# Products that nobody reads, issued on TensorE where it waits in the first and the last batch of a decoder layer

### What does this kernel compute?

```python
def reference(x, ctx, ...):
    # self-attention, causal, one k and v head
    qkv = x @ w_attn
    att = softmax(where(causal, q @ k.T * scale, -inf)); y = (att @ v) @ w_proj
    x = layernorm(x + y)
    # cross-attention on ctx, q and k RMS-normalised by head
    q = rmsnorm(x @ Wq, q_gamma); k, v = split(ctx @ Wkv); k = rmsnorm(k, k_gamma)
    x = layernorm(x + softmax(q @ k.T * scale) @ v @ Wproj)
    # feed-forward with weights of +1 and -1
    w = (weights >= 0) * 2 - 1
    return layernorm(x + clip((x @ w.T) * scale + bias, -100, 100))
```

### What does the change do?

The method keep_busy(n) issues n matmuls of 128x128 bf16 weights (select) with 512 columns (causal, repeated) into the output bank, and no one reads the result. Calls of it are placed: ahead of the first projection (8), ahead of the first batch's self maxima (10) and each of their tiles (1); and for the last batch alone ahead of the second half of the cross maxima's tiles (1 each), the transpose of the maxima (4), the first cross score chunk (11) and each later one (1), the cross output projection (2), the transposes of x2 (16) and the feed-forward product (2). Ahead of the first projection TensorE now also waits for the constants, and ahead of cross maxima tile 8 of the last batch for the output bank to be free.

```diff
+LOAD_WAIT, START_WAIT, MAX_WAIT, ROWS_WAIT, NORM_WAIT, COPY_WAIT = 8, 10, 4, 11, 16, 2
...
         def _(pe):
+            def keep_busy(n):
+
+                for _ in range(n):
+                    pe.matmul(out_banks[0][:, :], select[:, :, :].rearrange("p h q -> p (h q)"),
+                              causal[:, :].unsqueeze(1).to_broadcast([P, 512 // QB, QB]), start=True, stop=True,
+                              skip_group_check=True)
+
...
                 if u == 0:
                     if b == 0:
                         pe.wait_ge(const_set, 6)
+                        keep_busy(START_WAIT)
                     pe.wait_ge(signal["qS_stacked"], done(b, "qS_stacked"))
                     pe.wait_ge(signal["kS_low"], done(b, "kS_low"))
                 w = Use("maxS", u, b)
                 if w.n:
                     pe.wait_ge(w.drained, w.n)
+                if b == 0:
+                    keep_busy(1)
...
                 w = Use("maxX", u, b)
                 if w.n:
                     pe.wait_ge(w.drained, w.n)
+                if b == B - 1 and u >= 8:
+                    if u == 8:
+                        out_free(b, "X", 0)
+                    keep_busy(1)
...
             def turn_max(tag, units):
                 def emit(b, k):
+                    if tag == "X" and b == B - 1:
+                        keep_busy(MAX_WAIT)
...
             def qkX(b, c):
+                if b == B - 1:
+                    keep_busy(ROWS_WAIT if c == 0 else 1)
...
                 def step(b, k):
                     if b == 0:
                         pe.wait_ge(loaded, n_loaded)
+                    if tag == "X" and b == B - 1:
+                        keep_busy(COPY_WAIT)
                     source = Use("t2" + tag, 0, b)
...
             def x2T_(b, k):
+                if b == B - 1:
+                    keep_busy(NORM_WAIT)
                 pe.wait_ge(signal["x2"], done(b, "x2"))
...
             def ffn(b, k):
                 if b == 0:
                     pe.wait_ge(ffn_set, 1)
+                if b == B - 1:
+                    keep_busy(COPY_WAIT)
                 source = Use("x2T", 0, b)
...
+            pe.wait_ge(const_set, 6)
+            keep_busy(LOAD_WAIT)
             pe.wait_ge(wa_in, 32)
```

### What does the profiler show before the change?

How to read it: one execution, slowest core, us unless ns; L and a number is a source line. 1 busy time by engine, 2 the same in 40 slices (tenths; PEclk the granted TensorE clock), 3 DMA queues, 4 the chain that set the end, 5 groups by cost and what they waited for, 6 DMA issues and landing times. The chain is left out here.

```text
span 703.1 us, 15837 instructions
## 1 busy us (share of the span) xinstructions
PE 645.2 (92%) x5488; PEld 450.0 (64%) x5488; DVE 539.3 (77%) x1160; ACT 435.8 (62%) x849; POOL 336.6 (48%) x306
## 2 busy tenths in 40 slices
PE   4789799999999999999999999999999999978682
PEld 3455466676768677776767676777767676545241
DVE  2463788878888988898988889888989898675814
ACT  2426386767768585857677685858576767645240
POOL 3216472644637372736445373727364555625101
PEclk9899999999999999999999999999999999998775
DMA  5043333332323233333323232333323231303000
GB/s 157 8 145 91 90 93 92 92 92 67 90 78 90 76 92 105 93 107 92 107 72 89 78 90 72 94 105 93 107 77 106 78 92 47 107 2 105 1 16 30
DMA packets 64511, 58.31 MB, mean 83 GB/s; under 512 B 9136, under 2 KB 64176, under 8 KB 64432
## 3 DMA queue, kind: packets, MB, share of 16 engines
q1 hardware_dynamic: 64432, 57.31, 29.1%
HBM read 14.81 MB, written 4.19 MB: 27 GB/s over the span
## 5 line engine op out<-in xcount | busy, mean ns | idle before, releaser
L854 DVE TENSOR_REDUCE peakX<-work 128x2 f32<-128x512 f32 x256 | 158.3, 682 | 9.3 <-PE work L446 9.2
L1077 POOL TENSOR_SCALAR_AFFINE_SELECT ptS<-ptS 128x512 f32<-128x512 f32 (+1 forms) x96 | 80.4, 844 | 145.7 <-ACT ptS L711 143.6
L719 ACT ACTIVATE ptX<-score 128x512 f32<-128x512 f32 x256 | 138.1, 620 | 12.1 <-PE score L488 11.0
L842 DVE TENSOR_REDUCE peakS<-work 128x2 f32<-128x512 f32 (+3 forms) x176 | 104.0, 634 | 14.6 <-PE work L432 14.6
L711 ACT ACTIVATE ptS<-score 128x512 f32<-128x512 f32 x192 | 103.0, 604 | 19.5 <-PE score L475 16.6
L488 PE MATMUL score<-qaX,kaX 98*128 98x256 bf16 x512 | 93.8, 287 | 11.1 <-DMA qaX<-negX 9.3
L1107 POOL TENSOR_SCALAR ve<-mv 128x2 f32<-128x2 f32 x48 | 15.7, 327 | 172.2 <-DVE mv L950 172.2
L446 PE MATMUL work<-kaX,qaX 96*128 96x256 bf16 x512 | 89.5, 273 | 5.1 <-DMA qaX<-q_parts 2.7
L1091 POOL TENSOR_TENSOR k_rsq<-k_msq,halfpow 128x32 f32<-128x32 f32 x16 | 87.2, 5451 | 2.6 <-POOL k_msq L1086 0.4
L1091 POOL TENSOR_TENSOR q_rsq<-q_msq,halfpow 128x32 f32<-128x32 f32 x16 | 86.9, 5431 | 2.3
L446 PEld LDWEIGHTS work<-kaX,qaX 96*128 96x128 bf16 x512 | 46.1, 97 | 52.1 <-issue 15.4
(11 more groups left out here) (115 smaller groups left out, 1196.4 us busy)
## 6 DMA issues: line engine op xcount, KB each, us to landing
qaS<-partS SPq DMA_DIRECT2D x96, 128.0 KB, 2.4
kaX<-k_parts SPq DMA_DIRECT2D x96, 128.0 KB, 2.4
qaX<-q_parts SPq DMA_DIRECT2D x96, 128.0 KB, 2.4
xT<-in_xT SPq DMA_DIRECT2D x16, 256.0 KB, 3.1
ctxT<-in_ctxT SPq DMA_DIRECT2D x16, 256.0 KB, 3.0
x_res<-in_x SPq DMA_DIRECT2D x16, 256.0 KB, 3.0
out<-x SPq DMA_DIRECT2D x16, 256.0 KB, 2.3
wkvx<-in_wkv SPq DMA_DIRECT2D x1, 512.0 KB, 6.6
```

Source lines behind the costliest of these rows:

```text
L719: act.activation(ptX[:, kt, h:h + 2, :].rearrange("p h q -> p (h q)"), score_of(b, "X", c)[:, :], ACT.Exp, scale=SCALE).then_inc(signal["e ...
L842: dve.tensor_reduce(peak["S"][:, 0:HC * BLOCKS].rearrange("p (x i) -> p i x", i=BLOCKS)[:, i, x:x + n], w[:, 0:n * keys].rearrange("p (j k ...
L854: dve.tensor_reduce(top[:, t, h:h + 2], w[:, :].rearrange("p (h k) -> p h k", h=2), AX.X, ALU.max).then_inc(w.drained, 1)
L1077: pool.affine_select(out=pt, in_=pt, compare_op=ALU.is_ge, fill=0.0, base=0, pattern=[[0, pairs], [QB, BLOCKS // 2], [0, DC], [1, QB]], ch ...
```

### What were the times without the change?

| what | value |
|---|---|
| time, median of 3 | 703.37 us (702.85 to 705.15) |
| profiled execution: time, span | 704.78 us, 703.1 us |
| busy share: TensorE, VectorE, ScalarE, GpSimd | 92%, 77%, 62%, 48% |
| granted clock by slice, 40 slices, tenths of full speed | 9899999999999999999999999999999999998775 |
| granted clock at 660 to 672, 672 to 676, 676 to 680, 684 to 700 us | 0.50, 0.83, 1.00, 0.50 |
| TensorE idle ahead of its first product | 6.41 us |
| TensorE idle ahead of the first self maxima | 3.18 us, ended by the DMA qaS<-partS |
| TensorE idle ahead of the last cross scores | 3.22 us, ended by the DMA qaX<-negX |
| VectorE's reduction of a self maxima tile, mean | 634 ns |

### Did it help?

New time over old: 0.9888, so faster.

The changed kernel took 696.76 us (median of 6 runs, 693.41 to 698.87) against 703.11 us before: ratio 0.9888, 95% interval 0.9860 to 0.9916, so 7.9 us (5.9 to 9.8) faster by the ratio and 6.35 by the medians. The profiled execution took 695.47 us, with a span of 693.8 us.

The account below looks back on a forecast made before the run. TensorE, 92% busy at nearly full clock in steady state, is untouched there; gains come where one batch runs alone. Start 1.9 plus end 4.4 make 6.3 us, less 0.6, from 703.11: 697.6 us, range 695.2 to 701.2.

Parts of the forecast that it names:

- The end, forecast 4.4 us: Last batch's chain after the last cross maxima: holding TensorE's clock up there saves 4.4 us in all.
- the first output product: In the end: 2.67 us at the lower clock against 1.93 for the second, so 0.7 us saved.
- the cross projection: In the end: 2.85 us at the lower clock against 1.89 at full clock, so 0.9 us saved.
- the feed-forward product: In the end: 3.79 us at the lower clock against 1.89 at full clock, so 1.9 us saved.
- the small pieces: In the end: three small pieces, including the transposes and the first score, save about 0.9 us, estimated by halving.
- The price of the products in the end: At most 0.27 us each: 11 fill 3.0 of a 3.22 us wait, 16 fill 4.3 of 4.46; they just fit.
- The way named for the other side: Clock falls anyway; 11 and 16 products overrun their waits by up to 2.7 and 4.1 us, near 708; slower 0.05.
- One group sized from the trace: The 16 products between cross projection and transposes of x2: they fill 4.3 us of the 4.46 us wait.
- The start, forecast 1.9 us by a faster first projection: First batch's query projection: eight products ahead lift the clock before the weights land, 3.78 us towards 1.89, saving 1.9.
- The products ahead of and between the tiles of the self maxima: First batch's self maxima are bound by VectorE, 0.63 us a tile, so products between them give and cost nothing.
- A term without a row: 0.6 us taken off the forecast gain for a stretch where the clock falls anyway.

### Why was the prediction right, and where its steps were not?

The forecast was 697.6 us with a range of 695.2 to 701.2; the kernel took 696.76. The main cause of the outcome is the one named for the end: the added products keep TensorE's granted clock at 1.00 where it had fallen to 0.50, and the stretch from the last cross maxima's transpose to the end takes 38.34 us instead of 42.75. It makes a little more than half: with the products of the last batch alone the kernel took 699.27 us against 703.40 (ratio 0.9944). The rest, with the products of the first batch alone, is 699.78 us (ratio 0.9953), and there the reason given covers less than a quarter (0.55 us in the profile of the changed kernel). That the start's share did not fall short of its forecast is luck: what the forecast did not have brought the rest and more.

**The end, forecast 4.4 us: right.** From the last cross maxima's transpose to the end the kernel took 42.75 us before and 38.34 after, 4.41 less. The pieces: the first output product 0.76 (forecast 0.7), the cross projection 0.84 (0.9), the feed-forward product 1.78 (1.9), and the small pieces 1.04 (0.9), of which the transposes of x2 are 0.46, the maxima's transpose 0.15 and the cross scores 0.43. They sum to 4.42. That it is the clock, and not the order of the work or an added wait, is shown by the same products at the same places with 64 columns instead of 512: the granted clock was 0.50 from 656 to 660 and from 684 to 688 us, the feed-forward product took 3.79 us, and the end 42.57. That every term came out is owed to the one profile from which the forecast had them. In four more kernels that do not hold the clock in the end, the first output product took 1.91 to 3.32 us, the cross projection 2.01 to 3.69 and the feed-forward product 3.52 to 3.79; only the length of the whole, 41.96 to 42.57 us, is steady.

**The price of the products in the end: right.** They were forecast to fit into the waits by at most 0.27 us each, and took about 0.22; 0.85 us of the wait ahead of the cross scores and 1.02 ahead of the transposes of x2 are left over. The way named for the other side, overrun at a low clock, did not come up, since the clock never fell there.

**One group sized from the trace was worth less than it seems.** Without the 16 products ahead of the transposes of x2 the end took 39.72 us, 1.4 more than with them (one profile). TensorE was idle for 4.48 us ahead of the transposes, and yet the granted clock was 1.00 from 678 to 682 us; it was 0.57 from 682 to 686, within the feed-forward product, which took 3.42 us, and the transposes kept their 0.67. So work behind a wait is not all at the lower clock.

**The start, forecast 1.9 us by a faster first projection: more was saved (3.3 us), and most of it otherwise.** The step that failed is that eight products ahead lift the clock before the weights land. They themselves followed each other by 0.43 us, at the lower clock; the clock rose only within the projection, which went from 3.78 to 3.23 us, 0.55 instead of 1.9. In two more kernels with the same start it took 3.18 and 2.18 us: the moment at which the clock rises differs. The Trainium skill, page "TensorE: Matmul & The Clock Gate", section "What's actually happening", says that the number of cold matmuls varies between runs of one kernel with the clock gate's phase at its start; these three numbers agree. All in all the first self maxima were transposed at 22.3 to 23.2 us in the four kernels with the first batch's products, and at 24.1 to 24.7 in three without them (the kernel before, the one with the last batch's products alone, and the one with 29 products of 16 columns ahead of the first projection), 1.5 us on the mean; a kernel with 128 such products, at 26.10 us, is left out of this, as a code load more falls beside its first stacking.

**The products ahead of and between the tiles of the self maxima were forecast to give and cost nothing, since VectorE sets the pace there. It does, but they gave something.** From the first tile to the transpose the kernel took 7.39 us before and 7.28 after (15.93 to 23.21). VectorE's eleven reductions run back to back but for one wait behind the third, where TensorE has the second batch's key and value projection; the wait went from 0.64 to 0.51 us. In the four kernels with these products the granted clock stayed at 1.00 there, that projection took 1.08 us, and the stretch took 6.72 to 7.28 us; in the four without, the clock fell to 0.50 within it, the projection took 1.59 to 2.02, and the stretch 7.39 to 8.56. The kernel before has the shortest of these four, so its profile shows only 0.1 us of it; a part of the start's gain is the clock of this stretch and not of the first projection. The products have a cost, too: with 64 columns instead of 512, at the same full clock, VectorE has no such wait and the stretch takes 6.72 us (16.29 to 23.01) instead of 7.28.

**What the forecast had not seen: added instructions move TensorE's code loads.** The 29 products of the first batch are code. With 29 products of 16 columns ahead of the first projection, which leave that projection at its 3.78 us, the kernel took 702.36 us against 704.65, ratio 0.9973 (0.9954 to 0.9991): 1.9 us without a rise of the clock. With 128 of them, which by size make one load more and put the following ones back to where they were, it took 705.98 us (ratio 1.0027). What a load does is shown: in the kernel before, one 16 KB load falls into the second batch's stacking, and its six transfers take 4.60 us to issue; with the load elsewhere they take 3.83. Over the eight profiles taken, all 151 issues that took over one and a half times the median of their transfer overlap such a load. That this makes the 1.9 us is argued, not shown. The stacking is not where they were gained: from the first self to the first cross transpose, with the stacking in it, the kernel with 29 tiny products took 72.15 us against 71.61. From the first self to the last cross transpose, where no product is added before the last batch, the five kernels with moved loads take 631.8 to 634.3 us and the three with unmoved ones 635.5 to 636.2; but each is one profile, and four kernels with equally much code up to the last batch differ by 2.6 us in the greater part of this stretch.

The Trainium skill, page "Runtime: NRT & Kernel Launch", section "Instruction fetch mechanics", says that engines stream their code in blocks of 16 KiB, and that crossing a block is mostly hidden. The trace agrees on the size (44 loads, 0.72 MB) and shows a cost in another place: issues of the DMA queue that a load overlaps took 0.7 to 0.8 us longer in the stacking.

**A term without a row: 0.6 us off for a stretch where the clock falls anyway.** Such a stretch is there: from 28 to 36 us the first batch's scores wait on ScalarE and nothing keeps TensorE full, and the granted clock was 0.95 and 0.62 in the two halves of that stretch before, and 0.63 and 0.52 after. But no loss shows in it: from the first self maxima's transpose to the second batch's stacking it is 9.28 us before (24.11 to 33.39) and 9.29 after (23.21 to 32.50).

**What stays open.** The difference between the start's 3.3 us and the 1.9 of the 29 tiny products, 1.4, agrees with the 1.5 us by which the first self maxima came earlier, but the intervals of both ratios are as wide as that. Which of the moved loads save time, and whether it is they alone, was not isolated: from the first to the last cross transpose the waits for the maxima's rows are shorter in four of the five kernels, not in all. A part of the 0.9 us by which the self maxima's transpose came earlier in the changed kernel is that its first projection starts earlier, at 6.02 us against 6.41; over the eight profiles it starts between 5.88 and 6.41 us, with and without products ahead of it.

### What carries over to other kernels?

Where a chain of short steps leaves TensorE idle behind a full stretch, read the granted clock by stretches and compare the same product at both levels; useless products that end before the awaited data arrives gave that difference back here, with 512 columns and not with 64. Size them by the wait, and check in the trace whether they delay the engine that sets the pace. An edit that adds instructions to TensorE also moves its code loads, so a gain of a few tenths of a per cent is put down to the edit's idea only after the same number of nearly empty instructions has been timed alone. And a piece's price at the lower clock, read from one profile, can move to its neighbour in the next; the length of the whole stretch is the safer measure.

### What was not expected of the hardware?

- A 16 KB code load of TensorE delays transfers that another engine's queue issues: one issue in the second batch's stacking took 1.4 us instead of 0.6, and all 151 issues of the eight profiles that took over one and a half times their median overlap a load.
- Eight products, 0.43 us apart, from 2.56 us on, did not raise the clock before the projection that followed them at 6.02 us; products of 64 columns in the waits of the end did not hold it (granted clock 0.50), products of 512 columns did (1.00). Among the tiles of the first self maxima, where TensorE has other work between them, both held it (1.00).
